# Mamba-2 scan of a decoder layer: decays from paired half-chunk sums, a fused state update, x dt made by ACT, and B and C copied one step ahead

### What is the reference?

```python
dt = jax.nn.softplus(dt + dt_bias)
A = -jnp.exp(A_log)
dA = jnp.exp(dt * A)

def step(h, inputs):
    dA_t, dt_t, B_t, x_t, C_t = inputs
    dBx = jnp.einsum('bh,bn,bhp->bhpn', dt_t, B_t, x_t)
    h = h * dA_t[:, :, None, None] + dBx
    y = jnp.einsum('bhpn,bn->bhp', h, C_t)
    return (h, y)
_, ys = jax.lax.scan(step, h0, (tm(dA), tm(dt), tm(Bm), tm(x), tm(Cm)))
y = jnp.moveaxis(ys, 0, 1) + D[None, None, :, None] * x
y = y.reshape(b, l, D_INNER)
y = rmsnorm(y * jax.nn.silu(z), ssm_norm_w)
return jnp.einsum('ble,de->bld', y, out_proj_w)
```

### What was edited?

The log decays of a chunk are summed first per half chunk: four products with a constant matrix, ahead of the scan, put the high and low parts of 64 rows on 128 partitions (a_pairs). In each step the triangle then has half the columns for each half chunk, and three decay matmuls of 512 columns stand where four stood; the third operand is a broadcast of a_step. The exp, with its 1,024 columns, keeps its size, in another order, and the mask writes it back in the order by heads. The constants come by one more DMA. The state's decay and addition, two VectorE operations of 512 columns (the decay for this step's batch row, the addition for the other), become eight scalar_tensor_tensor of 64 columns. x dt is made by ScalarE, eight multiplications of 64 columns into one of two buffers, one step ahead, except in step 0. ScalarE's copy of B and C for the next step follows them, ahead of its copy of the projection to mixed. gatedT_low moves into the region that a_upper leaves free.

```diff
-        later_high = sb("later_high", P, dtype=f32r)
...
+        later_half = sb("later_half", 2, P, dtype=f32r, life=early)
+        a_step = sb("a_step", 2, SSM_HEADS, dtype=f32r, life=early)
...
-        xdt = carve(work, at, SSM_HEADS, HEAD_DIM)
+        xdt = [carve(work, at, SSM_HEADS, HEAD_DIM), carve(work, [INNER], SSM_HEADS, HEAD_DIM)]
...
-        a_upper = carve(parts, at, 2, SSM_HEADS, P)
+        a_upper = carve(parts, at, 2, SSM_HEADS, HALF)
+        a_pairs = carve(parts, at, TILES, 2, SSM_HEADS)
+        gatedT_low = carve(parts, at, INNER // P, P)
...
-        decay_psum = psum[:, 0:SSM_HEADS * P].rearrange("p (h t) -> p h t", t=P)
-
+        decay_psum = psum[:, 0:SSM_HEADS * P].rearrange("p (u h t) -> p u h t", u=2, t=HALF)
...
-                nc.gpsimd.tensor_copy(a_step, log_parts[:, tile]).then_inc(a_copied, 1)
+                nc.gpsimd.tensor_copy(a_step, a_pairs[:, tile].bitcast(f32)).then_inc(a_copied, 1)
                 wait_alone(pool, a_copied, n + 1)
-                nc.gpsimd.affine_select(out=a_upper.rearrange("p a h t -> p (a h) t"),
-                                        in_=per_head(a_step.rearrange("p a h -> p (a h)"), P), compare_op=ALU.is_ge,
-                                        fill=0.0, base=0, pattern=[[0, 2 * SSM_HEADS], [1, P]], channel_multiplier=-1) \
+                nc.gpsimd.affine_select(out=a_upper.rearrange("p u h t -> p (u h) t"),
+                                        in_=per_head(a_step.rearrange("p u h -> p (u h)").bitcast(f32), HALF),
+                                        compare_op=ALU.is_ge, fill=0.0, base=1, pattern=[[0, 2 * SSM_HEADS], [2, HALF]],
+                                        channel_multiplier=-1) \
                     .then_inc(a_upper_ready, 1)
 
-            def weigh_state(n, tile):
+            def weigh_state(n, b, tile):
 
                 pool.wait_ge(xdt_ready, n + 1)
                 pool.wait_ge(edges_ready, 1)
                 need(pool, gain_filled, n)
-                nc.gpsimd.tensor_tensor(xw, xdt, per_head(edges[:, 2, tile, :], HEAD_DIM), ALU.mult).then_inc(xw_ready, 1)
+                nc.gpsimd.tensor_tensor(xw, xdt[b], per_head(edges[:, 2, tile, :], HEAD_DIM), ALU.mult).then_inc(xw_ready, 1)
...
-            pool.wait_ge(log_decay_ready, 1)
+            pool.wait_ge(pairs_ready, 2)
...
-            drain_tokens(i, 0), silu(i, 2), silu(i, 3)
+            drain_tokens(i, 0)
+            act_e.wait_ge(con_loaded, 32)
+            nc.scalar.copy(later_half, later_pair).then_inc(pairs_ready, 1)
+            silu(i, 2), silu(i, 3)
             start_pair(i, 2)
-            drain_tokens(i, 1), drain_tokens(i, 2), silu(i, 4), silu(i, 5)
-
+            drain_tokens(i, 1), drain_tokens(i, 2), silu(i, 4)
+            act_e.wait_ge(pairs_filled, 1)
+            nc.scalar.copy(a_pairs, bank(3, 2 * TILES * SSM_HEADS).rearrange("p (u t h) -> p t u h", u=2, t=TILES)) \
+                .then_inc(pairs_ready, 1)
+            silu(i, 5)
+
+
+            def weigh_input(n, b, tile):
+
+                act_e.wait_ge(xdt_ready, n)
+                need(act_e, intra_filled, n - 1)
+                need(act_e, xw_ready, n - 1)
+                for h in range(SSM_HEADS):
+                    weighed = nc.scalar.mul(xdt[b][:, h, :], xtok[:, tile, h * HEAD_DIM:(h + 1) * HEAD_DIM],
+                                            dt[:, tile, h:h + 1])
+                weighed.then_inc(xdt_ready, 1)
 
             def finish_step(n, tile, between=None):
 
...
 
             drain_tokens(BLOCKS - 1, 3), drain_tokens(BLOCKS - 1, 4)
             act_e.wait_ge(kv_filled, BATCH * KD + BATCH)
-            for c in steps(act_e, 0, CHUNKS):
+            for c in steps(act_e, 0, CHUNKS, last=1):
                 for b in range(BATCH):
                     n, tile = step_of(c, b)
                     last = step_of(c, 0) if b else step_of(c - 1, BATCH - 1)
-
-                    need(act_e, gain_filled, n - 1)
-                    nc.scalar.copy(cb_step[:, b], cb[:, tile]).then_inc(cb_copied, 1)
+                    following = step_of(c + 1, 0) if b else step_of(c, 1)
+                    if isinstance(n, int) and n == 0:
+                        nc.scalar.copy(cb_step[:, 0], cb[:, 0]).then_inc(cb_copied, 1)
                     act_e.wait_ge(decay_filled, n + 1)
                     nc.scalar.activation(decay_psum, decay_psum, ACT.Exp).then_inc(decay_ready, 1)
-                    if not (isinstance(n, int) and n == 0):
-                        finish_step(n - 1, last[1])
+
+                    def weigh_following():
+                        if not (isinstance(n, int) and n == TILES - 1):
+                            weigh_input(n + 1, 1 - b, following[1])
+                            need(act_e, gain_filled, n)
+                            nc.scalar.copy(cb_step[:, 1 - b], cb[:, following[1]]).then_inc(cb_copied, 1)
+
+                    if isinstance(n, int) and n == 0:
+                        weigh_following()
+                    else:
+                        finish_step(n - 1, last[1], weigh_following)
...
                         dve.wait_ge(t_drained, 5 * BLOCKS)
                     if not first:
                         gate_step(n - 1, last[1])
-
-                        dve.wait_ge(xw_ready, n)
-                    nc.vector.tensor_tensor(xdt, xtok[:, tile, :].rearrange("p (h e) -> p h e", h=SSM_HEADS),
-                                            per_head(dt[:, tile, :], HEAD_DIM), ALU.mult).then_inc(xdt_ready, 1)
+                    else:
+                        nc.vector.tensor_tensor(xdt[0], xtok[:, 0, :].rearrange("p (h e) -> p h e", h=SSM_HEADS),
+                                                per_head(dt[:, 0, :], HEAD_DIM), ALU.mult).then_inc(xdt_ready, 1)
                     dve.wait_ge(decay_ready, n + 1)
                     need(dve, intra_filled, n)
-                    nc.vector.tensor_tensor(decay, decay_psum, per_row(gram[:, tile, :], SSM_HEADS), ALU.mult) \
+                    nc.vector.tensor_tensor(
+                        decay.rearrange("p h (u t) -> p u h t", u=2), decay_psum,
+                        gram[:, tile, :].rearrange("p (u t) -> p u t", u=2).unsqueeze(2)
+                        .broadcast_to([P, 2, SSM_HEADS, HALF]), ALU.mult) \
                         .then_inc(mask_ready, 1)
                     if not first:
                         split_gated(n - 1)
...
                     if not first:
 
                         dve.wait_ge(gain_filled, n)
-                        dve.wait_ge(state_decayed, n)
-                        nc.vector.tensor_tensor(state[:, 1 - b], bank(5).rearrange("p (h e) -> p h e", e=HEAD_DIM),
-                                                state[:, 1 - b], ALU.add).then_inc(state_ready, 1)
-                    need(dve, state_ready, n - 1)
-                    nc.vector.tensor_tensor(state[:, b], state[:, b], per_head(edges[:, 1, tile, :], HEAD_DIM), ALU.mult) \
-                        .then_inc(state_decayed, 1)
+                        for h in range(SSM_HEADS):
+                            update = nc.vector.scalar_tensor_tensor(state[:, 1 - b, h, :], state[:, 1 - b, h, :],
+                                                                    edges[:, 1, last[1], h:h + 1],
+                                                                    bank(5)[:, h * HEAD_DIM:(h + 1) * HEAD_DIM],
+                                                                    ALU.mult, ALU.add)
+                        update.then_inc(state_ready, 1)
...
 
 
             pe.wait_ge(log_decay_ready, 1)
+            pe.wait_ge(con_loaded, 32)
             pe.wait_ge(taps_done, pair_end(BLOCKS - 1, 1))
+            for half in range(2):
+                at, width = half * TILES * SSM_HEADS, TILES * SSM_HEADS
+                last = product(bank(3)[:, at:at + width], [(pick[:, half, part, :], log_parts[:, :, part, :])
+                                                           for part in range(2)])
+            last.then_inc(pairs_filled, 1)
             pe.wait_ge(z_drained, TILES)
             for k, select in enumerate((upper, ones, later)):
                 at = k * TILES * SSM_HEADS
...
                                         log_decay.rearrange("p t h -> p (t h)"), start=True, stop=True)
             last.then_inc(edges_filled, 1)
             to_tokens(3, BLOCKS - 1), to_tokens(4, BLOCKS - 1)
-            pe.wait_ge(later_ready, 1)
+            pe.wait_ge(pairs_ready, 2)
             pe.wait_ge(wout_low_ready, 1)
 
             def transpose_gated(n):
...
 
                     pe.wait_ge(a_upper_ready, n + 1)
                     need(pe, mask_ready, n)
-                    for h in range(2):
-                        heads = slice(h * SSM_HEADS // 2, (h + 1) * SSM_HEADS // 2)
-                        last = product(bank(h), [(later_high, a_upper[:, part, heads, :]) for part in range(2)])
-                    last.then_inc(decay_filled, 1)
```

(47 more changed lines are left out.)

### What does the profiler show before the change?

How to read it: one execution, slowest core, us unless ns; L and a number is a source line. 1 busy time by engine, 2 the same in 40 slices (tenths; PEclk the granted TensorE clock), 3 DMA queues, 4 the chain that set the end, 5 groups by cost and what they waited for, 6 DMA issues and landing times.

```text
span 572.8 us, 8960 instructions
## 1 busy us (share of the span) xinstructions
PE 510.1 (89%) x3140; PEld 434.4 (76%) x3140; DVE 391.4 (68%) x672; ACT 271.5 (47%) x533; POOL 239.3 (42%) x233
## 2 busy tenths in 40 slices
PE   1988899599999996899999993799999989999994
PEld 1877788466777775689889882699899868888884
DVE  2738865677999999756854778777897454646333
ACT  5786467634444446653431662556655342314140
POOL 1442022899998885434341452000520033334151
PEclk9998999699999998899999996899999999999998
DMA  8100320200000003300000000000000000101011
GB/s 313 41 2 2 35 34 2 101 1 1 0 0 0 0 0 106 151 0 1 2 1 1 1 0 1 0 2 2 1 2 1 1 0 2 38 1 38 1 37 37
DMA packets 12172, 13.70 MB, mean 24 GB/s; under 512 B 5482, under 2 KB 10346, under 8 KB 11882
## 3 DMA queue, kind: packets, MB, share of 16 engines
q1 hardware_dynamic: 12138, 13.25, 7.4%
HBM read 10.35 MB, written 2.26 MB: 22 GB/s over the span
## 4 chain that ended last, share of the span: by engine, by line
PE 70%; DVE 13%; ACT 5%; POOL 5%; issue 4%; DMA 1%; DVEq 0%; POOLq 0%; SPq 0%; ACTq 0%
PE psum L1513 50%; PE psum L1833 6%; PE psum L1708 4%; PE psum L1820 3%; DVE stream L1325 2%; DVE q_pairs L1395 2%; DVE work L1238 2%; PE psum L1554 1%; DMA wide<-in_win 1%; POOL work L670 1%; PE psum L1722 1%; ACT psum L925 1%; PE psum L1596 1%; POOL act_low L724 1%; DVE hT_low L1129 1%
## 5 line engine op out<-in xcount | busy, mean ns | idle before, releaser
L724 POOL TENSOR_TENSOR act_low<-late,act_high 128x512 fp32r<-128x512 f32 x44 | 57.0, 1295 | 71.0 <-ACT act_high L970 71.0
L962 ACT ACTIVATE late<-psum 128x512 f32<-128x512 f32 (+1 forms) x48 | 28.6, 597 | 81.4 <-PE psum L1513 81.2
L1339 DVE TENSOR_TENSOR late<-late,psum 128x512 f32<-128x512 f32 x44 | 30.0, 685 | 42.5 <-PE psum L1513 39.8
L1154 DVE SCALAR_TENSOR_TENSOR work<-psum,vec,work 128x509 f32<-128x509 f32 (+2 forms) x72 | 48.3, 739 | 0.0
L538 POOL TENSOR_SCALAR block_in_rstd<-cross_mean_var 128x4 f32<-128x4 f32 x4 | 0.8, 194 | 107.0 <-DVE cross_mean_var L1454 106.8
L970 ACT CAST act_high<-late 128x512 fp32r<-128x512 f32 (+1 forms) x48 | 29.5, 615 | 31.3 <-PE psum L1513 23.8
L1046 ACT ACTIVATE prob<-prob 128x616 f32<-128x616 f32 x32 | 23.0, 718 | 42.0 <-DVE prob L1420 42.0
L1708 PEld LDWEIGHTS psum<-work 128*128 128x128 f32 x256 | 29.8, 191 | 14.7 <-DVE work L1238 12.8
L1310 DVE TENSOR_TENSOR late<-psum,stream 128x256 f32<-128x256 f32 x32 | 13.4, 423 | 40.0 <-PE psum L1513 33.3
L1833 PEld LDWEIGHTS psum<-values,probT 128*128 128x128 f32 (+1 forms) x320 | 36.9, 191 | 3.6 <-ACT probT L1039 3.5
L1513 PE MATMUL psum<-work 128*128 128x512 f32 (+2 forms) x86 | 37.0, 532 | 2.9 <-ACT work L923 2.1
(11 more groups left out here) (218 smaller groups left out, 1594.4 us busy)
## 6 DMA issues: line engine op xcount, KB each, us to landing
stream<-in_x SPq DMA_DIRECT2D x4, 512.0 KB, 7.8
out<-late SPq DMA_DIRECT2D x4, 512.0 KB, 2.9
ffn_gu<-in_ffn_gu SPq DMA_DIRECT2D x1, 1536.0 KB, 8.5
mlp_gu<-in_mlp_gu SPq DMA_DIRECT2D x1, 1408.0 KB, 5.9
wide<-in_win SPq DMA_DIRECT2D x1, 768.0 KB, 5.7
mlp_down<-in_mlp_down SPq DMA_DIRECT2D x1, 768.0 KB, 4.2
ffn_down<-in_ffn_down SPq DMA_DIRECT2D x1, 768.0 KB, 9.8
keys<-keys SPq DMA_DIRECT2D x4, 154.0 KB
```

What stands on the lines that cost most here:

```text
L724: nc.gpsimd.tensor_tensor(act_low[:, m, :], act[:, m % 2, :], act_high[:, m, :].bitcast(f32), ALU.subtract).then_inc(p.act_ready, 1)
L962: nc.scalar.activation(silu_gate[0:rows, m % 2, :], bank(2 + 2 * (m % 2))[0:rows], ACT.Silu) \
L1154: nc.vector.scalar_tensor_tensor(conv[:, m + u, shift:], psum[:, at + 512 * u:at + 512 * u + BLOCK - shift], conv_w[:, conv_place[m + u], ...
L1339: nc.vector.tensor_tensor(act[:, m % 2, :], silu_gate[:, m % 2, :], bank(3 + 2 * (m % 2)), ALU.mult) \
```

### How fast was the old version?

| | |
|---|---|
| median of 3 runs | 577.4 us (575.68 to 579.3) |
| profiled execution, its own time | 574.48 us |
| its span | 572.8 us |
| busy in the span | PE 510.1, DVE 391.4, ACT 271.5, POOL 239.3 us |
| busy in 121.5 to 215 us (steps of the scan, 93.5 us) | PE 90.25, DVE 84.69, ACT 38.85, POOL 85.51 us |
| granted TensorE clock in that stretch | 1.00 |
| the span's chain of waits, by engine | PE 70%, DVE 13%, ACT 5%, POOL 5%, issue 4% |

### What was expected?

The loop exp, mask, sixteen products, projection, decay products was taken to bound late scan steps. Gains of 3.8 us there and about 1 in first steps, against 0.4 ahead, net 4.4 less: 573.0 us, range 569.0 to 578.5.

### Faster or slower?

Faster: a run takes 1.0% less time than it did.

The changed kernel takes 571.17 us (median of 10, 568.91 to 574.24), the kernel before 577.52 us on the same chip (median of 10, 575.31 to 579.3). The ratio is 0.9895, 95% interval 0.9868 to 0.9922: faster by 1%, 6.35 us by the medians. The profiled execution took 569.55 us, with a span of 567.2 us against 572.8.

The account below looks back on a forecast made before the run.

Parts of the forecast that it names:

- a case that had been given 23 in 100: Whole kernel: faster than the kernel before by over 1%, chance 0.23.
- the case within 1%: Whole kernel: time within 1% of the kernel before, chance 0.65.
- the step that named the loop: Late scan steps: exp, mask, products, projection, decay products close each; one matmul less gives 15 x 0.25 = 3.8 us.
- the slow first steps: First scan steps, where VectorE and GpSimd held the loop: about 1 us gained.
- What was held to be beside the loop: Scan: relief of VectorE and GpSimd gives nothing in most steps, about 1 us in the first ones.
- list of dangers: Scan: strongest way to lose was small operations costing more than their columns, 0.35 us or more apiece.
- eight fused updates of 64 columns: VectorE in each scan step: 0.28 us each, less with overlap, about 1.6 to 2.2 us for eight.
- The rival: Small operations on VectorE or ScalarE: 0.35 us or more each, steps 7.1, kernel about 581; slower by over 1%: 0.12.
- the place of ScalarE's copy: Scan steps: copy of B and C no longer right before the exp, worth at most a few hundredths of a us.
- the pair sums and their copy: Ahead of step 0: pair sums and their copy on ScalarE cost about 0.4 us.

### Why the prediction held, and which of its terms were off

The forecast was 573.0 us with a range of 569.0 to 578.5; the kernel took 571.17 against 577.52 before, ratio 0.9895 (0.9868 to 0.9922), which is faster by just over 1%, a case that had been given 23 in 100. The interval reaches into the case within 1%, which had 65.

**The main cause.** Each step of the scan is closed by a loop: exp on ScalarE, mask on VectorE, sixteen products and the projection on TensorE, then the decay products of the next step. The change takes one of four decay matmuls of 512 columns out of it. The late steps went from 6.86 to 6.61 us on average. With the fourth matmul put back alone, the changed kernel's late steps were 6.83 to 6.89 us again and the kernel took 575.34 us, level with the kernel before on the same chip (575.78, ratio 1.0006). In the 15 steps the matmul accounts for 3.66 us of the 5.23 that the scan became shorter by. The forecast had 3.8 for this term, and the step that named the loop was right.

**The first steps.** The forecast gave 1 us for the slow first steps of the kernel before, and named VectorE and GpSimd together. They gave 1.57 us (102.78 us for the 15 steps before, 101.21 with four matmuls and all other parts of the change), so the term was too small by a third. Half of it, 0.78 us, lies in the third to fifth steps, and the halved select is enough for it: with VectorE's work as before and four matmuls, but the select halved (and the early copy of B and C), they took 6.82 to 6.87 us, where they had taken 7.06 to 7.16. In those steps of the kernel before GpSimd's addition of the skip had waited for VectorE's state decay, 1.83 us instead of 1.28. The other half, 0.80, is the second step's, where both engines count: with three matmuls it took 6.46 us, 7.10 with VectorE's old work, and 7.62 with the select done twice. How the 0.80 divides was not shown, as the granted clock was down to 0.85 in the second step of the run with four matmuls and VectorE's old work.

**What was held to be beside the loop.** The forecast treated the relief of VectorE and GpSimd as worth only those first steps. Taken one at a time this was nearly so: with x dt and the state update put back on VectorE the kernel took 571.47 us with steps of 6.60, and with the select done twice, alone, 571.65 us in its one execution, with steps of 6.68. Taken together it was wrong. With both, the steps were 7.39 us and the kernel took 583.2, GpSimd going round without a gap. And the kernel before with nothing but three decay matmuls and the early copy took 586.2 us, by the ratio 1.1% more than before (1.0113). Nine of its steps took 6.6 us, but every fourth took 10.1 to 10.3, the last 8.65: x dt on VectorE, which took 0.68 us in the steps between, took 2.48 us when the select of 2.27 us had begun 0.33 us ahead of it. That kept TensorE from its sixteen products for 2.0 us, and in the three longest steps the granted clock then fell, to a mean of 0.71 of full speed up to the next exp in the one looked at, which cost another 1.4 to 1.7. The shorter loop without the relief lost; the halved select alone was enough to let it pay. That condition was missing in the forecast, whose list of dangers had only the cost of the small operations.

**The small operations.** The forecast allowed 1.6 to 2.2 us for the eight fused updates of 64 columns. They took 1.61 us, and VectorE was busy about 5.4 us a step, where some 6 had been forecast. A single one shows 0.274 us, but they follow each other at 0.19. The rival, 0.35 us or more each and a slower kernel of 581 us, did not come about: ScalarE's eight multiplications took 2.01 us, 0.335 us each with starts 0.24 apart, and ended well before anything waited for them. The Trainium skill, page "VectorE: DVE Perf Modes", section on the TRN2 errata, has rows of fixed cycles per instruction. Estimates from them are 224 + 64 cycles at 1.2 GHz for ScalarE from SBUF, 0.240 us, and 120 + 64 at 0.96 GHz for VectorE from PSUM, 0.192 us (the fused update has one input there and one in SBUF). The trace agrees with both, if they are read as the distance of one start from the next (0.24 and 0.19), and not as the duration of one (0.335 and 0.274).

**B and C one step ahead.** The forecast called the place of ScalarE's copy worth a few hundredths of a us a step. With the copy back between the copy to mixed and the exp, the 15 steps took 0.73 us more, 0.05 a step. I doubted this before the experiment and expected 0.26; the first figure was right. That kernel's median, 575.77 us, is higher for another reason, as its profiled execution lost 5.9 us behind the scan (the granted clock, below).

**The head.** The forecast charged 0.4 us ahead of the first step for the pair sums and their copy. From the end of the log decays to the first exp it went from 5.15 us (107.27 to 112.42) to 6.02 (106.16 to 112.18), so 0.87 us: the term was half of the truth. ScalarE waited 0.83 us for the pair sums before its copy of 0.37. It did not show in the sum, as the log decays ended 1.11 us earlier in that execution. The first exp lay between 111.63 and 114.28 us in the runs of this study, and that scatter is not explained.

**The sum.** 3.66 + 1.57 + 0.24 (first exp earlier) + 0.13 (behind the scan) is 5.6 us, the difference of the spans. The forecast's net was 4.4. Without the earlier end of the log decays, which differs between executions of the same code (108.10 us in the run with the fourth matmul, 106.16 in the changed kernel), the scan's terms give 3.66 + 1.57 - 0.87 = 4.36. That this is the forecast's net is in part luck: the gain in the first steps and the cost of the head were both set too low, by 0.57 and 0.47 us. The remaining 0.75 us between spans and medians is not located; it is smaller than the interval of the ratio.

### What carries over to other kernels?

Read what closes the loop, step by step, from the starts of one instruction that comes once a step; a cut on that loop is worth its length, and a cut beside it nothing, until the next engine's own round is longer. Then look for pairs of VectorE and GpSimd operations on SBUF that a shift of a quarter of a microsecond would bring over each other: three matmuls for four, with the early copy, made this kernel 1.1% slower, and the same cut with a GpSimd operation of half the length made it 0.7% faster (ratio 0.9932). Here it was enough to relieve either partner, as far as a select of 1,024 columns done twice stands for one of 2,048.

### What did the runs show of the hardware?

**VectorE and GpSimd shut each other out for a whole instruction.** A multiplication with both inputs in SBUF took 0.68 us, or 2.48 when a GpSimd select of 2.27 us had begun before it; in the other direction GpSimd's addition of 1.28 us took 1.74, its select 1.41 for 1.15 and its cast of 16 columns 0.70 for 0.20 when VectorE came first. The select of 2,048 columns took 2.00 us where no such VectorE operation ran as it began, so that its 2.27 hold a wait too. VectorE's mask, which has one input in PSUM, took 1.23 us in the kernel before with the select beside it, and 1.21 behind it: it did not stretch. Which of two that start together waits can change: in the kernel before the addition of the skip and the state's decay, started 0.01 us apart, took 1.83 and 0.68 us in the third step, 1.28 and 1.82 in the fifth. The Trainium skill, page "SBUF — State Buffer", section "SBUF: two separate sides", calls the pair of ports that both share an exclusive lock, held to its end by whichever starts first of a GpSimd operation and a VectorE operation with two SBUF inputs (the latter only against a GpSimd operation that reads SBUF). By that rule the multiplication of 0.68 us waits out the select and ends at most its own length after it; the trace agrees (0.54 us).

**A stall can have a period of several steps.** In the kernel before with three matmuls it came every fourth step, with 6.6 us in the three between. An average of 7.4 us a step would hide it.

**A wait of TensorE can cost more than its length.** TensorE ran the scan at the full granted clock (1.00, 2.4 GHz), waited 2.02 us for the late mask, and in three cases of four the clock fell in the work that followed: 0.54 on average over 191.3 to 195.0 us, a stretch that mixes the two levels, where the starts of the projection's passes came 0.21 us apart instead of 0.11. The same 32 matmuls took 5.57 us instead of 4.11. What decides whether it falls is not shown.

**The granted clock behind the scan differs between executions.** The run with VectorE's work as before had its profiled execution at 575.12 us, although its scan ended at 209.69, as in the changed kernel at 569.55. The windows of both (columns: stretch, us, busy time and instructions of PE, PEld, DVE, ACT and POOL, granted clock, DMA share, GB/s; the changed kernel first):

```profile
215.00:240.00 25.00, 17.99 (x79) 14.55 (x78) 18.76 (x26) 16.70 (x38) 12.46 (x10) 0.86 0.38 148
240.00:400.00 160.00, 146.03 (x927) 129.58 (x926) 115.63 (x193) 76.19 (x140) 43.07 (x37) 0.96 0.00 1
```

```profile
215.00:240.00 25.00, 18.50 (x73) 14.93 (x72) 18.74 (x27) 15.78 (x36) 12.75 (x9) 0.73 0.38 147
240.00:400.00 160.00, 147.34 (x895) 130.78 (x894) 111.22 (x185) 74.85 (x137) 43.09 (x37) 0.93 0.00 1
```

The granted clock is 0.73 of full speed instead of 0.86 where the MLP begins, and 0.93 instead of 0.96 after it: means over stretches in which it changed between its two levels, 1.2 and 2.4 GHz. Four other executions of that kernel took 570.42 to 571.82 us, a fifth 574.87. The run with the copy of B and C at its old place had 0.73 and 0.94 in the same windows of its profiled execution, which is where the time outside its scan lies. What decides between the two was not tried. It is why a change of 0.25 us a step is judged here by the steps and not by one total.
